# Cross-attention and quantised feed-forward on one core: residual sums of five groups by accumulating transfers

## The chip, the core and the metric

One core of a Trainium2 chip runs the kernel; the other seven are idle. The metric is the device time of one execution in microseconds. The engines are TensorE (PE, with its weight loads shown apart as PEld), VectorE (DVE), ScalarE (ACT), GpSimd (POOL) and SyncE (SP, which here only issues transfers). Each engine works through its own program in order; they meet in semaphores.

## What is computed

For 64 sequences of 64 positions, x has 128 features and the context 256:

```python
x = x + xattn(ctx_2048, layernorm(x), mask, mask, W_src, b_src, W_tgt, b_tgt, W_out, b_out)   # 8 heads of 16
x = x + ffn(layernorm(x), w_gate, w_up, w_down)

def fp4_linear(x, w):            # both sides rounded to an 8-value grid, one scale for 16 elements
    return einsum('bsk,nk->bsn', fp4_quant_dequant(x), fp4_quant_dequant(w))
# ffn: h = silu(fp4_linear(x, w_gate)) * fp4_linear(x, w_up);  fp4_linear(h, w_down)   # 128 -> 352 -> 128
```

Everything is float32. The change concerns the last sum: x after attention, called x2 here, plus the result of the down product.

## The kernel before

The 4096 rows of x are 32 tiles of 128 rows; four tiles make a group (NG = 8 groups, NT = 32 tiles), two tiles a unit (UNITS = 16). x and x2 of all tiles stay on the chip in x_all. There are two stages.

Attention runs over steps k = 0 to 8; a step works on up to five groups at once at different points of their way. x2_add (DVE, line 771) adds the output product to x_all and counts x2_ok. Every load of the kernel is issued by SP in this stage (lines 222 to 250), some small ones by ACT.

The feed-forward stage runs over tiles. Each engine's order is a hand-written loop over m (tiles) or u (units), and the loops say at which m or u each piece of work stands:

- PE (line 1316 on): at m come gate_up(m), at m % 4 == 1 the transposes of the next x group, h_transpose(m - 7), down(m - 8). down(n) of groups 0 to 5 writes d_bank, a single PSUM bank; so the first down product of group g waits until the bank of group g - 1 has been read (line 1212).
- ACT (line 665): at m come silu(m), h_inverse at even m, xqT_evac, hT_evac(m - 7), h_abs((m - 3) // 2) at odd m, and y2_abs, the magnitudes of an x group, for groups 6 and 7 at m = 8 and 19.
- DVE (line 994): at m come h_product(m), residual of group (m - 7) / 4 - 1 where that is whole and under 5, h_round(m / 2 - 2) at even m, h_max and h_reciprocal at odd m, and pieces of the x work of groups 6 and 7.
- POOL (line 454): at u come hq_unit(u - 2), h_scales(u), y_unit(u), and pieces of the x work, among them y_of for group 6 at u = 2 and for group 7 at u = 8 (the input of y2_abs). h_round writes what hq_unit scales and y_unit writes what h_abs and h_round read.

The way of a unit is thus: gate and up on PE, silu on ACT, h_product, h_max and h_reciprocal on DVE, h_inverse on ACT, y_unit on POOL, h_abs on ACT, h_round on DVE, hq_unit on POOL, h_transpose on PE, hT_evac on ACT, down on PE.

The end of a group: residual(g) for groups 0 to 4 (DVE, line 955) waits for the group's four down products, adds d_bank and x_all into one of two buffers y_out[g % 2], and counts yo_ok[g]; SP stores the buffer (store, line 213). The buffer is written again two groups later, after the store has landed (out_d). Groups 5 and 6 are split already: ACT copies the bank (down_evac, line 659), and DVE adds x2 at the very end (residual_sum, line 961). Group 7 is added by residual_last in two parts.

```python
for m in range(NT + LAG + 1):          # ACT, line 665; LAG is 7
    if m >= NT and (m - LAG - 1) % TILES == 0 and (m - LAG - 1) // TILES - 1 in D_BY_ACT:
        down_evac((m - LAG - 1) // TILES - 1)
    if m < NT:
        silu(m)
```

Of the kernel before, what the change touches and what calls it, by code (L numbers as in the profile page):

```python
# [28 lines left out]
WALL = WBLK + IP // BLK  # L29
UNITS = NT // 2  # L30
LAST_U = UNITS - 1
D_BY_ACT = (NG - 3, NG - 2)
LAG = 7
EPS = 1e-5
BIG = 1e30
# [24 lines left out]
def xattn_ffn(nc, x, ctxT, mask_pairs, mask_rows, WsT, bkvq, WtT, WoT, bo, wg, wu, wd, out):  # L60
    with ExitStack() as ctx:
# [3 lines left out]
        def sem(name):  # L65
# [81 lines left out]
        ld_ws, ld_wt, ld_b, ld_o, ld_fw, ld_mb0, ld_mb = (  # L147
            sem(n) for n in ("ld_ws", "ld_wt", "ld_b", "ld_o", "ld_fw", "ld_mb0", "ld_mb"))
        out_d = [sem(f"out_d{s}") for s in range(2)]

        c_zero, c_id, c_sel, c_head, c_bk, mb_zero, v_zero, hq_zero, w_zero, nm_ok, bo_pe, bo_ok = (
            sem(n) for n in ("c_zero", "c_id", "c_sel", "c_head", "c_bk", "mb_zero", "v_zero", "hq_zero",
# [47 lines left out]
        @block.sync  # L200
        def _(sp):
            def load_x(g):
                sp.dma_start(x_all[:, tiles(g), :], x_tiles[:, tiles(g), :]).then_inc(ld_x[g], 16)

            def load_c(g):
                past(sp, pe_v, g - 3)
                sp.dma_start(cT[g % 4][:, :, :], cT_halves[:, :, g * GT:(g + 1) * GT]).then_inc(ld_c[g], 16)

            def load_m(g):
                t = slice(g * GT, (g + 1) * GT)  # L210
                sp.dma_start(mask_bc[:, t], mask_rows[:, t].to_broadcast([P, GT])).then_inc(ld_m[g], 16)

            def store(g):
                sp.wait_ge(yo_ok[g], 1)
                sp.dma_start(out_tiles[:, tiles(g), :], y_out[g % 2][:, :, :]).then_inc(out_d[g % 2], 16)

            def store_last(part, t):
                sp.wait_ge(yo_ok[NG - 1], part)
                n = slice(NT - TILES + t.start, NT - TILES + t.stop)
                sp.dma_start(out_tiles[:, n, :], x_all[:, n, :]).then_inc(out_d[1], 16)  # L220

            load_x(0)
            load_c(0)
            sp.wait_ge(mb_zero, 1)
            for p in range(PAIRS // 2):
                load_pairs(sp, p, slice(0, TILES), ld_mb0)
            load_m(0)
            load_x(1)
            load_c(1)
            sp.wait_ge(w_zero, 2)  # L230
            for r, w in ((0, wg), (1, wu)):
                sp.dma_start(w_all[0:WP, r * WBLK // 2:(r + 1) * WBLK // 2, :].rearrange("p (r n) k -> p r (n k)", r=WR),
                             w.rearrange("(r p) k -> p r k", p=WP)).then_inc(ld_fw, 16)
            sp.dma_start(w_all[:, WBLK:WBLK + NB_H, :].rearrange("p n k -> p (n k)"), wd).then_inc(ld_fw, 16)
            load_m(1)
            load_x(2)
            sp.dma_start(woT[:, :, :], WoT.rearrange("(c p) o -> p c o", p=P)).then_inc(ld_o, 16)
            sp.dma_start(b_out[:, 0, :], bo.to_broadcast([P, D])).then_inc(ld_o, 16)
            load_c(2)
            load_x(3)  # L240
            load_m(2)
            for g in range(3, NG):
                if g == 4:
                    sp.wait_ge(pe_av, 1)
                if g + 1 < NG:
                    load_x(g + 1)
                load_m(g)
                if g > 4:
                    sp.wait_ge(pe_av, g - 4)
                load_c(g)  # L250
            for g in range(NG - 1):
                store(g)
            store_last(1, slice(0, TILES - 1))
            store_last(2, slice(TILES - 1, TILES))
            sp.wait_ge(out_d[0], 16 * (NG // 2))
            sp.wait_ge(out_d[1], 16 * (NG // 2 + 1))

        @block.gpsimd
        def _(pool):
# [186 lines left out]
            def hq_first_tile():  # L446
# [4 lines left out]
                                        sch[LAST_U % 4][:, 0:NB_H].unsqueeze(2).to_broadcast([P, NB_H, BLK]),  # L451
                                        ALU.mult).then_inc(hqt_ok[0], 1)

            for u in range(UNITS + 2):
                if 0 <= u - 2 < LAST_U - 1:
                    hq_unit(u - 2)
                if u - 2 == LAST_U - 1:
                    hq_tile(0)
                    hq_tile(1)
                if u == 5:  # L460
                    xq_of(NG - 2)
                if u < UNITS:
                    h_scales(u)
                if u < LAST_U:
                    y_unit(u)
                if u == LAST_U:
                    y_tile(0)
                    y_tile(1)
                if u == UNITS + 1:
                    hq_first_tile()  # L470
                if u == 0:
                    xq_of(NG - 3)
                if u == 1:
                    scales2_of(NG - 2)
                if u == 2:
                    y_of(NG - 2)
                if u == 5:
                    rstd2_of(NG - 1)
                if u == 6:
                    xn2_of(NG - 1)  # L480
                if u == 7:
                    scales2_of(NG - 1)
                if u == 8:
                    y_of(NG - 1)
                if u == 10:
                    xq_of(NG - 1)

        @block.scalar
        def _(act):
# [168 lines left out]

            def down_evac(g):
                act.wait_ge(pe_dn, (g + 1) * TILES)  # L660
                past(act, out_d[g % 2], 16 * (g // 2))
                nc.scalar.copy(y_out[g % 2][:, :, :].rearrange("p t d -> p (t d)"),
                               (d_bank if g == D_BY_ACT[0] else next_d)[:, :]).then_inc(d_ok, 1)

            for m in range(NT + LAG + 1):
                if m >= NT and (m - LAG - 1) % TILES == 0 and (m - LAG - 1) // TILES - 1 in D_BY_ACT:
                    down_evac((m - LAG - 1) // TILES - 1)
                if m < NT:
                    silu(m)
                if m % 2 == 0 and 0 < m < NT:  # L670
                    h_inverse(m // 2 - 1)
                if m == 0:
                    y2_abs(NG - 3)
                    av_evac(NG - 1)
                if m % TILES == 1 and on(m // TILES + 1):
                    xqT_evac(m // TILES + 1)
                if 0 <= m - LAG < NT:
                    hT_evac(m - LAG)
                if m == NT:
                    h_inverse(LAST_U)  # L680
                if m % 2 and 0 <= (m - 3) // 2 < LAST_U:
                    h_abs((m - 3) // 2)
                if m == 8:
                    y2_abs(NG - 2)
                if m == 19:
                    y2_abs(NG - 1)
                if m == 2 * LAST_U + 3:
                    abs_tile(0)
                    abs_tile(1)

        @block.vector
        def _(dve):
# [259 lines left out]
                                               scalar=FLOOR * MAGIC, in1=uh[:, t, :],  # L952
                                               op0=ALU.max, op1=ALU.subtract).then_inc(rh_ok if t else round_tile_ok, 1)

            def residual(g):
                dve.wait_ge(pe_dn, (g + 1) * TILES)
                past(dve, out_d[g % 2], 16 * (g // 2))
                nc.vector.tensor_tensor(y_out[g % 2][:, :, :], d_bank[:, :].rearrange("p (t d) -> p t d", t=TILES),
                                        x_all[:, tiles(g), :], ALU.add).then_inc(yo_ok[g], 1)

            def residual_sum(g):
                dve.wait_ge(d_ok, D_BY_ACT.index(g) + 1)
                ys = y_out[g % 2][:, :, :]
                nc.vector.tensor_tensor(ys, ys, x_all[:, tiles(g), :], ALU.add).then_inc(yo_ok[g], 1)

# [28 lines left out]
            for m in range(NT + LAG + 2):  # L994
                if m < NT:
                    h_product(m)
                if (m - LAG) % TILES == 0 and 0 <= (m - LAG) // TILES - 1 < D_BY_ACT[0]:
                    residual((m - LAG) // TILES - 1)
                if m == 0:
                    s3_round(NG - 3)  # L1000
                if m % 2 == 0 and 0 <= m // 2 - 2 < LAST_U - 1:
# [26 lines left out]
                    block_reciprocal(NG - 1)  # L1028
                if m == 21:
                    s3_round(NG - 1)  # L1030
            for g in D_BY_ACT:
                residual_sum(g)
            residual_last(slice(0, TILES - 1))
            residual_last(slice(TILES - 1, TILES))
# [2 lines left out]
        def _(pe):  # L1037
# [161 lines left out]
            def down(n):  # L1199
                g, j = n // TILES, n % TILES  # L1200
                pe.wait_ge(t_ok, t_place["h", n] + 1)
                bank = d_bank if g < NG - 2 else next_d if g == NG - 2 else last_d[j]
                if n == NT - 1:
                    pe.wait_ge(rh_ok, LAST_U)
                if j == 0:
                    if g == NG - 1:
                        pe.wait_ge(d_ok, 1)
                    elif g == NG - 2:
                        pe.wait_ge(h_ok, NT - 1)
                    elif g > 0:  # L1210
                        pe.wait_ge(yo_ok[g - 1], 1)
                    pe.wait_ge(x2_ok, NG)
                    pe.wait_ge(w_sb, 3)
                for c in range(3):
                    last = nc.tensor.matmul(bank[:, j * P:(j + 1) * P], hT[n % 2][:, c, :], wdT[:, c, :],  # L1215
                                            start=(c == 0), stop=(c == 2))
                last.then_inc(pe_dn, 1)
# [111 lines left out]
```

## Time and profile before

| | |
|---|---|
| median of 3 runs | 195.42 us (195.29 to 196.22) |
| the profiled execution: its own time | 195.18 us |
| the profiled execution: its span | 193.0 us |
| PE, PEld busy | 183.4 (95%), 141.7 (73%) |
| DVE busy | 178.9 (93%) |
| ACT busy | 130.2 (67%) |
| POOL busy | 138.2 (72%) |
| granted TensorE clock | full in every slice |

The span reaches from the first to the last instruction of the profile; 2.18 us of the execution's own time lie around it. The attention stage ends at about 107 us, where the first gate product starts; the last one is at 179 us, and the remainder is the tail. A line such as L910 is line 910 of the kernel before.

### The profile page before, as it was taken

To read this page: it belongs to the slowest core of one execution; us is meant where nothing else is said; L and a number is where in the kernel's file an instruction comes from. 1 tells how busy PE (TensorE), PEld (TensorE's weight loads), DVE (VectorE), ACT (ScalarE), POOL (GpSimd) and SP (SyncE) were. 2 spreads that over 40 slices of the span, in tenths; PEclk is the share of its full clock that TensorE was granted. 3 is DMA by queue.
4 is the path that set the end of the run, shared out by engine and by line. 5 is a ranking of instruction groups with operands and counts; after the bars stand their busy time and mean duration, and the time that the engine had idled before them with its cause. 6 is when DMAs were issued, how large, how long until landed. Compare 5 with 4: busy or idle time off the path is not lost.

```text
span 193.0 us, 5839 instructions
## 1 busy us (share of the span) xinstructions
PE 183.4 (95%) x2098; PEld 141.7 (73%) x2098; DVE 178.9 (93%) x402; ACT 130.2 (67%) x277; POOL 138.2 (72%) x205
## 2 busy tenths in 40 slices
PE   7799989999999999999999999899999999899985
PEld 7574857859768698597786776566777886677884
DVE  6679999899999999999988999999999999999992
ACT  3507889869779698796968845475565673666761
POOL 6333595576698897984928489697999985776770
PEclk9999999999999999999999999999999999999999
DMA  5799239450120000000000000000101010101005
GB/s 187 257 270 371 79 104 288 163 165 0 23 94 0 3 3 3 2 0 5 3 3 0 3 2 0 0 2 5 54 0 58 0 54 0 54 5 56 0 3 163
DMA packets 13698, 11.99 MB, mean 62 GB/s; under 512 B 790, under 2 KB 10590, under 8 KB 13670
## 3 DMA queue, kind: packets, MB, share of 16 engines
q1 hardware_dynamic: 13086, 11.23, 18.6%
q10 hardware_dynamic: 584, 0.39, 0.6%
q8 instruction: 17, 0.28, 0.6%
q14 instruction: 11, 0.09, 0.1%
HBM read 9.52 MB, written 2.10 MB: 60 GB/s over the span
## 4 chain that ended last, share of the span: by engine, by line
PE 40%; POOL 32%; issue 14%; DVE 7%; DMA 3%; ACT 2%; POOLq 1%; ACTq 0%; DVEq 0%
POOL wq_y L404 10%; POOL hq L419 8%; PE bank L1124 6%; PE bank L1112 5%; POOL sch L411 3%; PE bank L1075 3%; PE a_pair L1075 3%; PE bank L1087 3%; PE bank L1118 3%; DMA wsT<-in_WsT 3%; POOL xn L291 2%; PE bank L1061 2%; PE bank L1133 2%; PE bank L1134 2%; PE bank L1097 2%
## 5 line engine op out<-in xcount | busy, mean ns | idle before, releaser
L1215 PE MATMUL bank<-wdT,hT 128*128 128x128 f32 x186 | 26.2, 277 | 1.7 <-issue 1.6
L1180 PE MATMUL bank<-guT,xqT 128*128 128x352 f32 x64 | 24.7, 468 | 1.0 <-DVE hh L910 0.9
L1215 PEld LDWEIGHTS bank<-wdT,hT 128*128 128x128 f32 x186 | 23.2, 191 | 2.6 <-issue 2.3
L1183 PE MATMUL bank<-guT,xqT 128*128 128x352 f32 x64 | 24.2, 459 | 0.0
L404 POOL TENSOR_TENSOR wq_y<-hh,ivh 128x704 f32<-128x704 f32 x15 | 21.2, 1411 | 3.0 <-ACT ivh L651 2.4
L419 POOL TENSOR_TENSOR hq<-wq_u,sch 128x704 f32<-128x704 f32 x14 | 19.4, 1388 | 4.6 <-DVE wq_u L936 4.5
L757 DVE TENSOR_REDUCE den<-prob 128x8 f32<-128x512 f32 x32 | 19.7, 664 | 0.0
L645 ACT COPY hT<-bank 128x384 f32<-128x384 f32 x32 | 15.2, 474 | 4.1 <-PE bank L1195 4.1
L632 ACT ACTIVATE a_pair<-wq_y 128x704 f32<-128x704 f32 x15 | 11.5, 765 | 8.8 <-DVE wq_u L936 7.4
L526 ACT ACTIVATE k_bd<-bank,bk_of,head_of 128x512 f32<-128x512 f32 x15 | 11.9, 803 | 7.9 <-PE bank L1112 7.9
L1183 PEld LDWEIGHTS bank<-guT,xqT 128*128 128x128 f32 x64 | 12.1, 190 | 6.8 <-ACT mask_bc L566 0.2
L1195 PEld LDWEIGHTS bank<-ident,hq 128*128 128x128 f32 x96 | 12.0, 141 | 6.5 <-issue 3.1
L566 ACT ACTIVATE mask_bc<-bank 128x352 f32<-128x352 f32 x32 | 14.7, 459 | 2.9 <-PE bank L1180 2.6
L1195 PE MATMUL bank<-ident,hq 128*128 128x128 f32 x96 | 15.9, 274 | 0.8 <-POOL hq L442 0.6
L910 DVE TENSOR_TENSOR hh<-bank,mask_bc 128x352 f32<-128x352 f32 x32 | 15.9, 497 | 0.3 <-ACT mask_bc L566 0.3
L1124 PE MATMUL bank<-wsT,cT 128*128 128x128 f32 x128 | 16.1, 277 | 0.0
L1112 PE MATMUL bank<-cT,wsT 128*128 128x512 f32 x32 | 15.1, 595 | 0.6 <-DMA wsT<-in_WsT 0.6
L1124 PEld LDWEIGHTS bank<-wsT,cT 128*128 128x128 f32 x128 | 15.0, 192 | 0.5 <-DVE q_m L731 0.4
L508 ACT COPY val<-bank 64x256 f32<-64x256 f32 x32 | 11.7, 365 | 5.3 <-PE bank L1124 5.0
L918 DVE TENSOR_REDUCE amh<-hh 128x44 f32<-128x748 f32 x16 | 14.9, 929 | 0.4
L291 POOL TENSOR_SCALAR xn<-x_all,nm,rs 128x128 f32<-128x128 f32 x32 | 14.0, 453 | 0.8
L700 DVE BATCH_NORM_STATS2 st<-x_all 128x6 f32<-128x128 f32 x64 | 13.6, 275 | 0.9 <-DMA x_all<-in_x 0.6
(144 smaller groups left out, 507.4 us busy)
## 6 DMA issues: line engine op xcount, KB each, us to landing
cT<-in_ctxT SPq DMA_DIRECT2D x8, 512.0 KB, 6.1
x_all<-in_x SPq DMA_DIRECT2D x8, 256.0 KB, 6.7
mask_bc<-in_mask_rows SPq DMA_DIRECT2D x8, 256.0 KB, 6.7
out_y<-mask_bc SPq DMA_DIRECT2D x7, 256.0 KB, 2.2
wsT<-in_WsT ACTq DMA_DIRECT2D x1, 256.0 KB, 4.9
out_y<-x_all SPq DMA_DIRECT2D x1, 192.0 KB, 2.0
w_all<-in_wg SPq DMA_DIRECT2D x1, 176.0 KB
w_all<-in_wu SPq DMA_DIRECT2D x1, 176.0 KB
```

The source lines that it names most:

```text
L291: last = nc.gpsimd.tensor_scalar(xn2[:, j * NB_X:(j + 1) * NB_X, :].rearrange("p n k -> p (n k)"), x_all[:, n, :], nm2[:, n:n + 1], rs2[:, ...
L404: nc.gpsimd.tensor_tensor(yh[i][:, :, :], hh[i][:, :, 0:BLK], ivh[i][:, :].unsqueeze(2).to_broadcast([P, 2 * NB_H, BLK]), ALU.mult).then_i ...
L419: nc.gpsimd.tensor_tensor(hq[i][:, :, 0:I].rearrange("p t (n k) -> p t n k", k=BLK), rh[i][:, :, :].rearrange("p (t n) k -> p t n k", t=2) ...
L645: nc.scalar.copy(hT[n % 2][:, :, :].rearrange("p c t -> p (c t)"), t_bank[place % 2][:, 0:IP]).then_inc(t_ok, 1)
L757: nc.vector.tensor_reduce(den[:, :, p, :], prob[g % 2][p][:, :, :].rearrange("r j (e s) -> r j e s", e=2), AX.X, ALU.add).then_inc(sum_ok, 1)
L910: nc.vector.tensor_tensor(hh[u % 2][:, t * NB_H:(t + 1) * NB_H, 0:BLK], gu_bank[(2 * n + 1) % 3][:, 0:I].rearrange("p (n k) -> p n k", k=BLK),
L1112: last = nc.tensor.matmul(w1[:, :], wsT[:, c, 0:D], cT[g % 4][:, c, :], start=(c == 0), stop=(c == 1))
L1124: last = nc.tensor.matmul(w0[:, j * P:(j + 1) * P], cT[g % 4][:, c, j * P:(j + 1) * P], wsT[:, c, D:2 * D], start=(c == 0), stop=(c == 1))
L1180: nc.tensor.matmul(gu_bank[2 * n % 3][:, 0:I], xqT[g % 2][:, t], guT[:, 0, :], start=True, stop=True).then_inc(pe_g, 1)
L1183: nc.tensor.matmul(gu_bank[(2 * n + 1) % 3][:, 0:I], xqT[g % 2][:, t], guT[:, 1, :], start=True, stop=True).then_inc(pe_u, 1)
L1195: last = nc.tensor.transpose(t_bank[place % 2][:, c * P:(c + 1) * P], hq[u % 2][:, n % 2, c * P:(c + 1) * P], ident[:, :])
L1215: last = nc.tensor.matmul(bank[:, j * P:(j + 1) * P], hT[n % 2][:, c, :], wdT[:, c, :], start=(c == 0), stop=(c == 2))
```

## The change

For groups 0 to 4 (SUMS_BY_DMA = 5) three things take the place of residual(g) and its store. SP stores x2 of the group from x_all straight into the output, as soon as x2_ok says so. ACT copies the down bank into y_out[g % 2] (down_evac, at m = 4g + 12, ahead of silu(m)), and the copy frees the bank for PE. POOL issues, at the start of its loop body for u = 2g + 6 and ahead of hq_unit, a transfer from y_out[g % 2] into the output that adds (accum_op), after it has waited for the landing of the x2 store and for the copy. The buffer is free again when that transfer has landed (add_d). Groups 5 to 7 are as before.

```diff
-D_BY_ACT = (NG - 3, NG - 2)
+SUMS_BY_DMA = NG - 3
 # SP
-            for g in range(NG - 1):
+            for g in range(SUMS_BY_DMA):
+                sp.wait_ge(x2_ok, g + 1)
+                sp.dma_start(out_tiles[:, tiles(g), :], x_all[:, tiles(g), :]).then_inc(x2_out[g], 16)
+            for g in range(SUMS_BY_DMA, NG - 1):
                 store(g)
...
 # POOL
+            def add_down(g):
+                pool.wait_ge(x2_out[g], 16)
+                pool.wait_ge(d_ok, g + 1)
+                nc.gpsimd.dma_start(out_tiles[:, tiles(g), :], y_out[g % 2][:, :, :], accum_op=ALU.add).then_inc(add_d[g % 2], 16)
             for u in range(UNITS + 2):
+                if u % 2 == 0 and 0 <= u // 2 - 3 < SUMS_BY_DMA:
+                    add_down(u // 2 - 3)
                 if 0 <= u - 2 < LAST_U - 1:
                     hq_unit(u - 2)
 # ACT
             def down_evac(g):
                 act.wait_ge(pe_dn, (g + 1) * TILES)
-                past(act, out_d[g % 2], 16 * (g // 2))
+                past(act, add_d[g % 2], 16 * (g // 2))
                 nc.scalar.copy(y_out[g % 2][:, :, :].rearrange("p t d -> p (t d)"),
-                               (d_bank if g == D_BY_ACT[0] else next_d)[:, :]).then_inc(d_ok, 1)
+                               (d_bank if g < NG - 2 else next_d)[:, :]).then_inc(d_ok, 1)
             for m in range(NT + LAG + 1):
-                if m >= NT and (m - LAG - 1) % TILES == 0 and (m - LAG - 1) // TILES - 1 in D_BY_ACT:
+                if (m - LAG - 1) % TILES == 0 and 0 <= (m - LAG - 1) // TILES - 1 < NG - 1:
                     down_evac((m - LAG - 1) // TILES - 1)
 # DVE
-            def residual(g):
-                dve.wait_ge(pe_dn, (g + 1) * TILES)
-                past(dve, out_d[g % 2], 16 * (g // 2))
-                nc.vector.tensor_tensor(y_out[g % 2][:, :, :], d_bank[:, :].rearrange("p (t d) -> p t d", t=TILES),
-                                        x_all[:, tiles(g), :], ALU.add).then_inc(yo_ok[g], 1)
...
-                if (m - LAG) % TILES == 0 and 0 <= (m - LAG) // TILES - 1 < D_BY_ACT[0]:
-                    residual((m - LAG) // TILES - 1)
...
-            for g in D_BY_ACT:
+            for g in range(SUMS_BY_DMA, NG - 1):
                 residual_sum(g)
 # PE, first down product of a group
                     if g == NG - 1:
-                        pe.wait_ge(d_ok, 1)
+                        pe.wait_ge(d_ok, NG - 2)
                     elif g == NG - 2:
                         pe.wait_ge(h_ok, NT - 1)
                     elif g > 0:
-                        pe.wait_ge(yo_ok[g - 1], 1)
+                        pe.wait_ge(d_ok, g)
```

## Rows read from the trace of the kernel before

**Rows 1.** Busy time by stretch: stretch, its length, then busy us of each engine

```profile
core 0: us, PE busy (x) PEld busy (x) DVE busy (x) ACT busy (x) POOL busy (x), PEclk, DMA share, GB/s
130.00:150.00 20.00, 19.26 (x117) 15.02 (x116) 19.59 (x38) 11.95 (x28) 17.94 (x23) 1.00 0.10 28
170.00:184.00 14.00, 13.97 (x92) 11.31 (x91) 13.60 (x23) 9.10 (x21) 10.37 (x12) 1.00 0.07 21
```

**Rows 2.** Timeline of PE: start us, us, engine, line, op, count, [idle before]

```profile
134.32 0.49 PE L1195 MATMUL bank<-ident,hq 128*128 128x128 f32 x3
135.47 0.91 PE L1215 MATMUL bank<-wdT,hT 128*128 128x128 f32 x6 [0.66 <-issue]
...
144.45 0.49 PE L1195 MATMUL bank<-ident,hq 128*128 128x128 f32 x3
145.03 0.91 PE L1215 MATMUL bank<-wdT,hT 128*128 128x128 f32 x6
...
153.94 0.49 PE L1195 MATMUL bank<-ident,hq 128*128 128x128 f32 x3
154.27 0.85 PE L1215 MATMUL bank<-wdT,hT 128*128 128x128 f32 x6
154.96 0.76 PE L1180 MATMUL bank<-guT,xqT 128*128 128x352 f32 x2
...
163.55 0.49 PE L1195 MATMUL bank<-ident,hq 128*128 128x128 f32 x3
164.99 0.91 PE L1215 MATMUL bank<-wdT,hT 128*128 128x128 f32 x6 [0.96 <-issue]
```

**Rows 3.** Timeline of DVE

```profile
87.63 0.68 DVE L775 TENSOR_TENSOR x_all<-bank,x_all 128x512 f32<-128x512 f32 x1
...
131.49 0.69 DVE L796 SCALAR_TENSOR_TENSOR r<-a,u 128x512 f32<-128x512 f32 x1
...
134.69 0.68 DVE L958 TENSOR_TENSOR mask_bc<-bank,x_all 128x512 f32<-128x512 f32 x1
...
155.33 0.46 DVE L910 TENSOR_TENSOR hh<-bank,mask_bc 128x352 f32<-128x352 f32 x1
...
159.95 1.75 DVE L796 SCALAR_TENSOR_TENSOR r<-a,u 128x512 f32<-128x512 f32 x1
```

**Rows 4.** POOL: busy time of its full stretch, one line's durations, its timeline

```profile
134.42:155.59 21.17, 20.01 (x25) 1.00 0.11 34
...
L281 POOL TENSOR_TENSOR rs<-ve,minus_half x8: 1007/1019/1031, 38.9 to 139.3; 128x4 f32<-128x4 f32 x8
...
134.42 1.39 POOL L419 TENSOR_TENSOR hq<-wq_u,sch 128x704 f32<-128x704 f32 x1 [0.99 <-DVE wq_u L936]
...
152.74 1.06 POOL L325 TENSOR_TENSOR y<-xn,iv 128x512 f32<-128x512 f32 x1
...
155.77 1.39 POOL L404 TENSOR_TENSOR wq_y<-hh,ivh 128x704 f32<-128x704 f32 x1 [0.18 <-ACT ivh L651]
...
159.73 1.43 POOL L404 TENSOR_TENSOR wq_y<-hh,ivh 128x704 f32<-128x704 f32 x1 [0.30 <-ACT ivh L651]
```

**Rows 5.** Timeline of ACT

```profile
134.44 0.76 ACT L632 ACTIVATE a_pair<-wq_y 128x704 f32<-128x704 f32 x1 [1.29 <-DVE wq_u L936]
135.13 0.45 ACT L566 ACTIVATE mask_bc<-bank 128x352 f32<-128x352 f32 x1
...
153.88 0.61 ACT L550 ACTIVATE a<-y 128x512 f32<-128x512 f32 x1
154.40 0.44 ACT L566 ACTIVATE mask_bc<-bank 128x352 f32<-128x352 f32 x1
...
163.96 0.76 ACT L632 ACTIVATE a_pair<-wq_y 128x704 f32<-128x704 f32 x1 [2.00 <-DVE wq_u L936]
...
182.05 0.59 ACT L662 COPY mask_bc<-bank 128x512 f32<-128x512 f32 x1
```

**Rows 6.** SP's output stores: issue ns min/median/max, first and last start, landing

```profile
L215 SPq DMA_DIRECT2D out_y<-mask_bc x7: 372/372/862, 135.4 to 188.8; - x7
...
DMA to landing us min/median/max: 2.2/2.2/2.7
```

More of the change, by code:

```diff
@@ L149, in xattn_ffn @@
         out_d = [sem(f"out_d{s}") for s in range(2)]
+        add_d = [sem(f"add_d{s}") for s in range(2)]
+        x2_out = [sem(f"x2_out{g}") for g in range(SUMS_BY_DMA)]
         c_zero, c_id, c_sel, c_head, c_bk, mb_zero, v_zero, hq_zero, w_zero, nm_ok, bo_pe, bo_ok = (
@@ L254, in _ @@
             store_last(2, slice(TILES - 1, TILES))
-            sp.wait_ge(out_d[0], 16 * (NG // 2))
-            sp.wait_ge(out_d[1], 16 * (NG // 2 + 1))
+            sp.wait_ge(add_d[0], 16 * 3)
+            sp.wait_ge(add_d[1], 16 * 2)
+            sp.wait_ge(out_d[0], 16)
+            sp.wait_ge(out_d[1], 16 * 3)
         @block.gpsimd
@@ L953, in h_round_tile @@
                                                op0=ALU.max, op1=ALU.subtract).then_inc(rh_ok if t else round_tile_ok, 1)
-            def residual(g):
-                dve.wait_ge(pe_dn, (g + 1) * TILES)
-                past(dve, out_d[g % 2], 16 * (g // 2))
-                nc.vector.tensor_tensor(y_out[g % 2][:, :, :], d_bank[:, :].rearrange("p (t d) -> p t d", t=TILES),
-                                        x_all[:, tiles(g), :], ALU.add).then_inc(yo_ok[g], 1)
             def residual_sum(g):
-                dve.wait_ge(d_ok, D_BY_ACT.index(g) + 1)
+                dve.wait_ge(d_ok, g + 1)
                 ys = y_out[g % 2][:, :, :]
```

## The prediction

> **What bounds the kernel now.** I read the stretch table first, for the feed-forward stage alone, since every part of the change that costs or saves an engine's time lies there [rows 1]. The reader is to see two full engines: between 130 and 150 us VectorE (DVE) is busy 19.6 of 20 us and TensorE (PE) 19.3, ScalarE (ACT) only 12. Then the PE timeline [rows 2]. Its instructions stand in fixed steps: three transposes take 0.33 us to the next start (153.94 to 154.27), the six down products 0.69 (154.27 to 154.96). Longer steps are stalls. Just ahead of the down products that open a new group the step is 1.15 instead of 0.33 (group 1, 134.32 to 135.47: 0.82 lost), 0.58 (group 2, 144.45 to 145.03: 0.25 lost), 0.33 (group 3, nothing lost) and 1.44 (group 4, 163.55 to 164.99: 1.11 lost). These wait for the residual of the group before: it starts at 134.69, takes 0.68 and ends at 135.37, and PE starts 0.10 later [rows 3]. So the waits that the change aims at cost 0.82 + 0.25 + 1.11 = 2.2 us in all. Then the GpSimd (POOL) timeline [rows 4]: from the hq product at 134.42 until 155.59 it holds 20.0 us of work in 21.17, and what is left are the gaps of under 0.1 us between neighbours. The first wait for another engine is the 0.18 ahead of 155.77. POOL is thus full for 21 us in the middle of the stage, although it is the third busiest over the span. Then ACT [rows 5], whose order matters more than its share.
>
> **The change, part by part.**
>
> x2 stored in attention: five 256 KB stores on SP. In SP's program they stand behind every load, so they hold back no load, and SP issued nothing else until the output stores; an issue takes 0.37 us of SP and the transfer lands in 2.2 us [rows 6]. Cost 0; what hides it is the time between the last x2 of these groups (87.63, 0.68 us) [rows 3] and the first add (after 135 us). Without that cover POOL would wait for the landing at the first add, up to 2.2 us.
>
> Residual off DVE: five instructions of 0.68 us, 3.4 us of DVE. Worth what the rest lets DVE keep, see below.
>
> Down bank copied by ACT: five copies at 0.59 us, the duration of the one copy of this form and size that ACT does already [rows 5], 2.95 us on an engine with 8 us in 20 free [rows 1]. But each stands in ACT's program at m = 12, 16, 20, 24, 28, behind the magnitude step h_abs of m - 1 and ahead of the silu of m. PE's first down product of the next group, the silu, and through it the product on DVE are queued behind it.
>
> POOL issues five accumulating DMAs, at the start of u = 6, 8, 10, 12, 14, each ahead of an hq product. No row of before shows POOL issuing a DMA. I call its cost on POOL c. Bounds: below, 0.37 us, what SP spends on the same transfer; above, 2.2 us, as if POOL were held until the landing [rows 6]. Nothing excludes an addition dearer than a plain store, but POOL need not wait for it. Between these I take c = 1.0 by the nearest POOL row: its tensor_tensor on 4 elements per partition, almost no data, still takes 1.0 us, so that software of this sort on POOL costs about that [rows 4]. By a page alone: the Trainium skill (DMA: Bandwidth & Descriptors, Specifications) gives about 1 us to the first byte for a DMA issued from GpSimd against 0.6 from SP; by that estimate c is at most about 1 and the sum the one below or less. No row here shows it.
>
> Now the path. *m = 12.* ACT's h_abs starts at 134.44 and the silu behind it at 135.13 [rows 5]; the copy takes that place, ends at 135.72, and down(4) starts at 135.82 against 135.47. The wait of 0.82 is not removed but grows by 0.35: the residual's 135.37 was earlier than ACT can be.
>
> *m = 20.* The adds of u = 6 and u = 8 both lie inside POOL's full stretch (ahead of its second and its fourth hq product), so all of POOL's work behind them is 2c later. Its y product for the last x group (152.74, 1.06 us, ends 153.80) then ends at 153.80 + 2c. ACT's y2_abs waits for exactly this (it starts at 153.88 today), and behind it stand copy and silu. The copy starts at 154.40 + 2c, ends at 154.99 + 2c, and down(12) starts at 155.09 + 2c against 154.27: PE is 0.82 + 2c late, where today there was no stall at all. What was early in between (DVE 0.6 us per residual saved) is lost in the same place: silu(20) starts some 0.52 after the copy, ends at 155.36 + 2c, so the DVE product that starts at 155.33 today comes at about 155.4 + 2c.
>
> *m = 24.* From there DVE runs without a gap, 0.1 + 2c behind today. ACT's h_abs, which waits for DVE's second rounding and starts at 163.96, comes at 164.06 + 2c, the copy 0.69 later at 164.75 + 2c, its end 165.34 + 2c, down(16) at 165.44 + 2c against 164.99: late by 0.45 + 2c.
>
> One thing can take 1.06 off this. Two rounding instructions of the x work are alike in form but take 0.69 and 1.75 us; the long one (159.95) started 0.22 us after POOL's y product (159.73) and was over only after POOL's had ended [rows 3, 4]. The Trainium skill (SBUF — State Buffer, Who interferes with whom) has the rule for it: a VectorE instruction with two SBUF inputs and a GpSimd instruction that reads SBUF exclude each other, and the second to issue is blocked. By that rule the trace agrees (1.75 against 0.69). The third add, at u = 10, pushes POOL's y product: POOL's program from 155.77 on would have it at about 159.0 + 3c with today's steps, or 160.0 + 2c at c = 1, against DVE's 160.05 + 2c. If it slips behind, DVE isn't blocked, and down(16) is late by 0.45 - 1.06 + 2c = -0.61 + 2c.
>
> *m = 28 and the tail.* Copy and adds of the last groups fall where POOL is busy 10.4 of 14 us and ACT 9.1 (170 to 184 us) [rows 1]: I cost them at nothing; if that cover were gone, c each. The tail (last residuals, two stores) is as before.
>
> Sum at c = 1.0: +2.45 if DVE is still blocked, +1.39 if not. The two starts are 0.05 us apart, so I take the middle, +1.9. Against the profiled execution, 193.0 us of span and 2.18 around it: 195.18 + 1.9 = 197.1. The median of the three runs is 0.24 above that execution, so for timed runs 197.2.
>
> **The rivals.** A measurement of this kernel tells 0.5% (1 us) from no change.
>
> *Forecast: POOL pays for the issues,* c of 1.0 give or take 60% (0.6 to 1.6: the dearest of POOL's own rows here, 1.4 for 704 elements a partition, is inside): -0.6 + 1.2 to 0.45 + 3.2, 195.8 to 199.0. For it: POOL's 21 us without a gap.
>
> *The issue is cheap,* c about 0.37 or below. The sum is -0.61 to +0.45, plus 0.74: 195.3 to 196.4, no change. For it: SP's 0.37. The Trainium skill (DMA: Bandwidth & Descriptors, Anatomy of one DMA) says that most of the fixed cost of a GpSimd DMA is the write's receipt and descriptor generation is small; by that rule this rival is the case. No row here shows it.
>
> *The other side, faster: the three waits vanish.* It needs c near 0 and a copy that is in time, so that neither y2_abs nor h_abs holds it. Then 2.2 us of stalls go and PE runs at its pace: 195.2 - 2.2 = 193.0. It decides at m = 20: only if y2_abs starts by about 153.1, 0.8 earlier than today. For it: DVE has 1.8 us less to do by then. Against it: POOL, not DVE, is full there.
>
> *POOL is held until the data has landed,* c = 2.2: -0.61 + 4.4 to 0.45 + 4.4, 199.0 to 200.0. Against it: SP isn't held (0.37 against 2.2).
>
> **How the numbers follow.** Forecast 0.56, held until landed 0.06, cheap issue 0.24, waits vanish 0.14. The first two are slower by over 0.5% (but for a corner of the first, set off by one of the cheap case), 0.62 together; 0.24 within 0.5%; 0.14 faster. The range leaves out the faster case and the dearest issue: from 195.0, the low end of the cheap case and some tenths for the tail, to 199.4, the high end of the forecast and part of the fourth case. The forecast's own range is 195.8 to 199.0.
>
> **What would show each step.** POOL: five DMA issues and the start-to-start time they take; the y product of the last x group 2c later than 152.74. ACT: copies at m = 12 and 20, the second behind y2_abs. PE: the step ahead of down(12) about 1.1 + 2c less what PE was already late instead of 0.33, and no residual on DVE. DVE: gaps around 155 to 157, where it had none. I am wrong if down(12) starts without a stall, if POOL's issues cost under 0.4 us, or if DVE stays without gaps while the time falls.

## The result, and the profile after

The changed kernel takes 197.5 us (median of 4 runs, 197.36 to 198.26) against 195.35 for the kernel before in the same session (195.28 to 196.22). The ratio is 1.0112 with a 95% interval of 1.0085 to 1.0138: slower, by about 2.15 us. The profiled execution took 197.51 us with a span of 195.6, against 195.18 and 193.0: 2.33 and 2.6 more. TensorE's granted clock is full in both.

The stretch table of the kernel after, over the stretches of [rows 1]:

```profile
core 0: us, PE busy (x) PEld busy (x) DVE busy (x) ACT busy (x) POOL busy (x), PEclk, DMA share, GB/s
130.00:150.00 20.00, 17.92 (x110) 13.88 (x109) 17.98 (x35) 12.14 (x28) 18.18 (x21) 1.00 0.13 15
170.00:184.00 14.00, 14.00 (x89) 11.16 (x88) 12.82 (x21) 9.40 (x22) 12.26 (x12) 1.00 0.35 40
```

Both engines that were full have lost: PE from 19.26 to 17.92 busy, DVE from 19.59 to 17.98. A part of DVE's fall is the work taken from it; PE's is not, since its work is the same. The PE timeline of the kernel after, the rows that answer to [rows 2], says where PE stands (L1201 are the transposes, L1221 the down products):

```profile
134.39 0.49 PE L1201 MATMUL bank<-ident,hq 128*128 128x128 f32 x3
135.88 0.91 PE L1221 MATMUL bank<-wdT,hT 128*128 128x128 f32 x6 [1.00 <-issue]
...
143.30 0.55 PE L1201 MATMUL bank<-ident,hq 128*128 128x128 f32 x3 [0.52 <-POOL hq L426]
...
145.54 0.49 PE L1201 MATMUL bank<-ident,hq 128*128 128x128 f32 x3
146.58 0.91 PE L1221 MATMUL bank<-wdT,hT 128*128 128x128 f32 x6 [0.55 <-issue]
...
153.86 0.55 PE L1201 MATMUL bank<-ident,hq 128*128 128x128 f32 x3 [0.39 <-POOL hq L426]
...
156.10 0.49 PE L1201 MATMUL bank<-ident,hq 128*128 128x128 f32 x3
157.99 0.91 PE L1221 MATMUL bank<-wdT,hT 128*128 128x128 f32 x6 [1.39 <-issue]
...
166.90 0.49 PE L1201 MATMUL bank<-ident,hq 128*128 128x128 f32 x3
167.60 0.91 PE L1221 MATMUL bank<-wdT,hT 128*128 128x128 f32 x6 [0.21 <-issue]
```

Read by the first down product of each group against [rows 2], PE is behind by 0.41 us (135.88), 1.55 (146.58), 3.72 (157.99) and 2.61 (167.60). The last of these is the span's 2.6: from the first down product of group 4 to the end PE's distance stays. The stall of 1.39 us stands where the kernel before had none, and PE now waits twice for POOL's hq product, which it never did in this stretch.

A product of POOL without an issue ahead of it, in the kernel before, and then the POOL timeline of the kernel after with its two first adding issues (L464 is the DMA issue, L426 the product, L418 the scale step behind it):

```profile
140.26 1.39 POOL L419 TENSOR_TENSOR hq<-wq_u,sch 128x704 f32<-128x704 f32 x1
141.73 0.36 POOL L411 TENSOR_SCALAR sch<-amh 128x44 f32<-128x44 f32 x1
```

```profile
140.31 1.51 POOL L464 DMA_DIRECT2D out_y<-mask_bc  x1
141.38 1.86 POOL L426 TENSOR_TENSOR hq<-wq_u,sch 128x704 f32<-128x704 f32 x1
143.33 0.37 POOL L418 TENSOR_SCALAR sch<-amh 128x44 f32<-128x44 f32 x1
...
151.04 1.34 POOL L464 DMA_DIRECT2D out_y<-mask_bc  x1
151.92 1.89 POOL L426 TENSOR_TENSOR hq<-wq_u,sch 128x704 f32<-128x704 f32 x1
153.91 0.36 POOL L418 TENSOR_SCALAR sch<-amh 128x44 f32<-128x44 f32 x1
...
155.69 1.06 POOL L332 TENSOR_TENSOR y<-xn,iv 128x512 f32<-128x512 f32 x1
```

The record of an issue overlaps that of the product behind it, so its price is read from start to start. From the issue to the scale step behind the product, 140.31 to 143.33, are 3.02 us; without an issue the product alone takes 1.47 to that step (140.26 to 141.73). The issue costs 1.55 us, the second one (2.87) 1.40. The product is recorded with 1.86 us instead of 1.39, but it begins at 141.38, while the issue is recorded until 141.82, and it ends 1.42 us after that. So the product need not be slower: a product that is held until the issue is over gives the same lines, and the half microsecond must not be counted twice. The y product of the last x group starts 2.95 us later than in [rows 4], 155.69 instead of 152.74: 1.55 + 1.40.

What this does on ACT, the rows that answer to [rows 5], and on DVE, in the kernel after (L646 is h_abs, L564 y2_abs, L676 the copy, L580 the silu; L924 is DVE's product):

```profile
134.50 0.76 ACT L646 ACTIVATE a_pair<-wq_y 128x704 f32<-128x704 f32 x1 [1.29 <-DVE wq_u L950]
135.20 0.58 ACT L676 COPY mask_bc<-bank 128x512 f32<-128x512 f32 x1
...
145.20 0.76 ACT L646 ACTIVATE a_pair<-wq_y 128x704 f32<-128x704 f32 x1 [0.84 <-POOL wq_y L411]
145.90 0.58 ACT L676 COPY mask_bc<-bank 128x512 f32<-128x512 f32 x1
...
156.78 0.63 ACT L564 ACTIVATE a<-y 128x512 f32<-128x512 f32 x1 [0.25 <-POOL y L332]
157.32 0.57 ACT L676 COPY mask_bc<-bank 128x512 f32<-128x512 f32 x1
157.78 0.47 ACT L580 ACTIVATE mask_bc<-bank 128x352 f32<-128x352 f32 x1
...
166.23 0.76 ACT L646 ACTIVATE a_pair<-wq_y 128x704 f32<-128x704 f32 x1 [0.50 <-DVE wq_u L950]
```

```profile
146.93 0.69 DVE L795 TENSOR_REDUCE am<-xn 128x32 f32<-128x512 f32 x1 [1.57 <-POOL xn L298]
...
158.28 0.53 DVE L924 TENSOR_TENSOR hh<-bank,mask_bc 128x352 f32<-128x352 f32 x1 [2.48 <-ACT mask_bc L580]
...
162.31 0.94 DVE L806 SCALAR_TENSOR_TENSOR u<-a,y 128x512 f32<-128x512 f32 x1
163.28 0.69 DVE L810 SCALAR_TENSOR_TENSOR r<-a,u 128x512 f32<-128x512 f32 x1
```

The chain is whole in these lines: POOL's late y product (155.69, 1.06 us) releases ACT's magnitudes at 156.78, the copy (157.32) and the silu (157.78) are queued behind them, and DVE has stood idle for 2.48 us when the silu releases its product at 158.28, 2.95 later than in [rows 3]. The rounding L810 takes 0.69 here where it took 1.75 in [rows 3]. DVE has one more gap, 1.57 us at 146.93, for the x work that POOL does behind its first issue.

### The profile page after: what moved, and what is told of

The parts are those of the page before. It is cut to its first block, busy times and chain, and to the rows that moved or that the text cites. A ratio compares the mean times of both kernels' runs of the same rounds, so it can differ in the third digit from the quotient of the medians.

```text
span 195.6 us, 5850 instructions
## 1 busy us (share of the span) xinstructions
PE 183.6 (94%) x2098; PEld 141.3 (72%) x2098; DVE 176.5 (90%) x397; ACT 132.9 (68%) x282; POOL 145.4 (74%) x210
## 3 DMA queue, kind: packets, MB, share of 16 engines
q0 software_dynamic: 2640, 1.31, 6.4%
## 4 chain that ended last, share of the span: by engine, by line
PE 53%; POOL 21%; issue 13%; DVE 7%; DMA 2%; ACT 2%; POOLq 0%; ACTq 0%; DVEq 0%
PE bank L1130 6%; POOL wq_y L411 5%; PE bank L1118 5%; PE bank L1221 5%; POOL hq L426 3%; PE bank L1186 3%; PE bank L1189 3%; PE bank L1081 3%; PE bank L1201 3%; PE a_pair L1081 3%; PE bank L1093 3%; PE bank L1124 3%; POOL xn L298 2%; PE bank L1067 2%; DMA wsT<-in_WsT 2%
## 5 line engine op out<-in xcount | busy, mean ns | idle before, releaser
L1221 PE MATMUL bank<-wdT,hT 128*128 128x128 f32 x186 | 26.2, 277 | 3.3 <-issue 3.2
L1221 PEld LDWEIGHTS bank<-wdT,hT 128*128 128x128 f32 x186 | 23.2, 191 | 4.4 <-issue 4.0
L426 POOL TENSOR_TENSOR hq<-wq_u,sch 128x704 f32<-128x704 f32 x14 | 21.8, 1559 | 1.7 <-DVE wq_u L950 1.6
L580 ACT ACTIVATE mask_bc<-bank 128x352 f32<-128x352 f32 x32 | 14.7, 460 | 7.6 <-PE bank L1186 7.5
L924 DVE TENSOR_TENSOR hh<-bank,mask_bc 128x352 f32<-128x352 f32 x32 | 16.2, 506 | 3.6 <-ACT mask_bc L580 2.8
L1201 PEld LDWEIGHTS bank<-ident,hq 128*128 128x128 f32 x96 | 11.9, 141 | 7.9 <-issue 2.8
L1201 PE MATMUL bank<-ident,hq 128*128 128x128 f32 x96 | 15.9, 275 | 1.7 <-POOL hq L426 1.1
L646 ACT ACTIVATE a_pair<-wq_y 128x704 f32<-128x704 f32 x15 | 11.5, 766 | 6.6 <-DVE wq_u L950 3.4
```

The costliest lines, as they stand in the source:

```text
L426: nc.gpsimd.tensor_tensor(hq[i][:, :, 0:I].rearrange("p t (n k) -> p t n k", k=BLK), rh[i][:, :, :].rearrange("p (t n) k -> p t n k", t=2) ...
L924: nc.vector.tensor_tensor(hh[u % 2][:, t * NB_H:(t + 1) * NB_H, 0:BLK], gu_bank[(2 * n + 1) % 3][:, 0:I].rearrange("p (n k) -> p n k", k=BLK),
L1201: last = nc.tensor.transpose(t_bank[place % 2][:, c * P:(c + 1) * P], hq[u % 2][:, n % 2, c * P:(c + 1) * P], ident[:, :])
```

## The experiments

The theory was: two causes, ACT's order (the copy behind the magnitude step) and POOL's price for each issue. The rivals were that the adding, not the issue, is dear, that the x2 stores disturb something, and that the idea of freeing the bank by ACT is at fault whoever sums. Every ratio is against the kernel before, run on the same chip.

**1. No work for POOL.** SP stores the copied bank plainly, so that nobody adds x2; ACT's copies stay.

```diff
 # SP, behind the x2 stores
+            for g in range(SUMS_BY_DMA):
+                sp.wait_ge(x2_out[g], 16)
+                sp.wait_ge(d_ok, g + 1)
+                sp.dma_start(out_tiles[:, tiles(g), :], y_out[g % 2][:, :, :]).then_inc(add_d[g % 2], 16)
 # POOL
-                if u % 2 == 0 and 0 <= u // 2 - 3 < SUMS_BY_DMA:
-                    add_down(u // 2 - 3)
```

> The changed kernel with the five adding transfers of POOL replaced by plain stores that SP issues (the x2 store is overwritten, so the output of groups 0 to 4 lacks x2). Copies and their place on ACT stay. Theory (POOL's issue costs about 1.5 us each, two of them on the way of y2_abs, and ACT's order costs on top): c falls to 0, the y product of the last x group starts at about 152.7 as in the kernel before, down(12) is still late by some 0.8 us against the kernel before, and the time is that of before -0.6 to +0.5 us, 194.8 to 195.9. Rival (the copies in ACT's order alone cost the 2 us): about 197.5, as the changed kernel. Rival (DVE was the bound, POOL's issue hid its gain): 193.0 to 193.5.

195.9 us, ratio 1.0035 (1.0004 to 1.0066), span 193.4: the upper end of the expectation. PE's stalls of the copies remain, at down(4), down(12) and down(16):

```profile
135.75 0.91 PE L1223 MATMUL bank<-wdT,hT 128*128 128x128 f32 x6 [1.00 <-issue]
...
154.94 0.91 PE L1223 MATMUL bank<-wdT,hT 128*128 128x128 f32 x6 [0.61 <-issue]
...
165.33 0.91 PE L1223 MATMUL bank<-wdT,hT 128*128 128x128 f32 x6 [0.98 <-issue]
```

Without POOL's part 1.6 us of the loss are gone, but nothing is gained: ACT's order alone eats what the change was to free.

**2. POOL issues and nothing else.** The kernel before, with POOL issuing the finished plain stores of groups 0 to 4 at the places of the adds.

```diff
+            def pool_store(g):
+                pool.wait_ge(yo_ok[g], 1)
+                nc.gpsimd.dma_start(out_tiles[:, tiles(g), :], y_out[g % 2][:, :, :]).then_inc(pool_d[g % 2], 16)
             for u in range(UNITS + 2):
+                if u % 2 == 0 and 0 <= u // 2 - 3 < NG - 3:
+                    pool_store(u // 2 - 3)
```

> The kernel before with one thing changed: the plain output stores of groups 0 to 4 are issued by POOL, at the places where the changed kernel has its adds; residual on DVE, no x2 stores, no copies. Theory: an issue costs POOL 1.4 to 1.5 us whether it adds or not; y2_abs starts 2.9 us late, the product of tile 20 on DVE 2.5 us late, the rounding of the x work isn't blocked any more (-1.06), and the time is 1.2 to 1.8 us over that of before: 196.6 to 197.2. Rival (adding makes the issue dear, a plain one costs POOL about 0.4): 195.3 to 195.7, and the issue takes under 0.6 us on POOL.

195.77 us, ratio 1.0039 (1.0008 to 1.0069), span 193.5. This expectation fell: it gave a plain issue the price of an adding one. The rival's issue of under 0.6 us did not come either. POOL's timeline of this kernel:

```profile
140.08 1.03 POOL L459 DMA_DIRECT2D out_y<-mask_bc  x1
141.13 1.40 POOL L422 TENSOR_TENSOR hq<-wq_u,sch 128x704 f32<-128x704 f32 x1
142.63 0.37 POOL L414 TENSOR_SCALAR sch<-amh 128x44 f32<-128x44 f32 x1
```

The first plain issue takes 1.05 us to the next start, the later ones 0.83; it does not overlap the hq product behind it, which takes 1.40. So the overlap and the longer record of the product come with the adding. The rest is paid back on DVE: its product of tile 20 starts at 156.55, 1.22 us later than in [rows 3], but the rounding behind it is no longer blocked (0.69 instead of 1.75). The first down product of group 4 comes at 165.50, only 0.51 late.

**3. The copies earlier.** The change, with ACT's copy one piece earlier: ahead of the magnitude step instead of behind it.

```diff
-                if (m - LAG - 1) % TILES == 0 and 0 <= (m - LAG - 1) // TILES - 1 < NG - 1:
+                if (m - LAG - 1) % TILES == 0 and SUMS_BY_DMA <= (m - LAG - 1) // TILES - 1 < NG - 1:
                     down_evac((m - LAG - 1) // TILES - 1)
...
+                if (m - LAG) % TILES == 0 and 0 <= (m - LAG) // TILES - 1 < SUMS_BY_DMA:
+                    down_evac((m - LAG) // TILES - 1)
                 if m % 2 and 0 <= (m - 3) // 2 < LAST_U:
```

> The changed kernel with each copy of groups 0 to 4 moved one step ahead in ACT's program: ahead of h_abs (and of y2_abs) of the tile before, where ACT waits anyway. POOL's adds stay. Theory: the copy is in time, down(4), down(8), down(12) and down(16) wait for nothing or only for what hq transposes cost; the hq products behind POOL's adds still hold PE at about 143.3 and 153.9 us. Step by step down(16) comes 1.9 us earlier than in the changed kernel: 195.6, 195.3 to 196.0. Rival (POOL is the whole cause, ACT's order none): within 0.4 us of the changed kernel's 197.5. Rival (ACT's order is the whole cause): 193.0 to 193.7.

196.57 us, ratio 1.0074 (1.0034 to 1.0114), span 194.8: 0.9 better than the change, 0.6 above the upper end of what was expected. In PE's timeline the waits for the bank are gone, and these two are the only ones that it marks between 130 and 175 us:

```profile
143.57 0.55 PE L1203 MATMUL bank<-ident,hq 128*128 128x128 f32 x3 [1.60 <-POOL hq L426]
...
154.15 0.55 PE L1203 MATMUL bank<-ident,hq 128*128 128x128 f32 x3 [0.97 <-POOL hq L426]
```

Both stand behind an adding issue. What the expectation lacked: the rounding of u (L808) is now the blocked one, 1.44 us where the kernel after had 0.94 and an undisturbed one takes 0.63, and this execution's stage began 0.28 later.

**4. Both: copies earlier, SP stores plainly.**

> Both at once: copies ahead of h_abs, plain stores by SP in place of POOL's adds (the output of groups 0 to 4 lacks x2). Theory: the three waits for the down bank (2.2 us) go and nothing takes their place but DVE's product of tile 22, still behind the long rounding: 193.3 to 193.9. Rival (DVE or POOL is full anyway and the waits are only where it shows): 194.5 to 195.4.

193.93 us, ratio 0.9926 (0.9911 to 0.9941), span 191.8: the upper end of the expectation. Between 130 and 175 us PE's timeline marks one wait, 0.35 us at 161.89, for DVE. This is what the idea is worth if the sum were free: 1.6 us by the medians (195.49 less 193.93), not the whole 2.2 us of the three waits. With the copies early, POOL's adds cost 2.6 us by the medians (196.57 against 193.93). The spans differ by 3.0 (194.8 against 191.8), but 0.3 of that lies ahead of the feed-forward stage, which began at 108.04 in the one execution and at 107.75 in the other.

**5. The x2 stores alone,** added to the kernel before, each landed ahead of the group's store.

```diff
+            for g in range(NG - 3):
+                sp.wait_ge(x2_ok, g + 1)
+                sp.dma_start(out_tiles[:, tiles(g), :], x_all[:, tiles(g), :]).then_inc(x2_out[g], 16)
```

> The kernel before plus the five x2 stores on SP during attention (written over later by the full sums). Theory: they cost nothing, the time is that of before within 0.3 us; the transfers land in 2 to 5 us each and nobody waits. Rival (their traffic slows the attention stage): the first gate product starts over 0.3 us later than in the kernel before and the time is 195.8 or more.

195.43 us, ratio 1.0014 (0.9990 to 1.0037): no difference. That rival falls. One of its signs did show: the first gate product of the profiled execution starts at 108.12 instead of 107.69. But that execution is 0.4 us longer than the one of the kernel before while the medians agree, and the changed kernel, with the same stores, starts it at 107.77.

**6. The change without the adding:** the same five issues at the same places, plain.

```diff
-                nc.gpsimd.dma_start(out_tiles[:, tiles(g), :], y_out[g % 2][:, :, :], accum_op=ALU.add).then_inc(add_d[g % 2], 16)
+                nc.gpsimd.dma_start(out_tiles[:, tiles(g), :], y_out[g % 2][:, :, :]).then_inc(add_d[g % 2], 16)
```

> The changed kernel with the adding taken out of POOL's five transfers (plain stores over the x2 stores, so that the output of groups 0 to 4 lacks x2). Theory (an adding issue holds POOL 1.4 to 1.5 us, a plain one 0.8 to 1.05, as in the run where POOL issued the plain stores): the y product of the last x group starts at 154.5 instead of 155.7, down(12) comes 1.0 to 1.2 us earlier than in the changed kernel, and the time is 196.0 to 197.0, the upper end if DVE's rounding of the x work is blocked by POOL's product again. Rival (the adding costs only in the memory, not on POOL): the y product at 155.7 and 197.5.

196.3 us, ratio 1.0050 (1.0036 to 1.0064), span 194.3. The issue group and POOL's queue in this kernel, and then the same two in the kernel after (issue ns min/median/max; packets, MB, share of 16 engines):

```profile
q0 software_dynamic: 400, 1.31, 1.7%
...
L464 POOL DMA_DIRECT2D out_y<-mask_bc x5: 808/813/1030, 140.3 to 177.2; - x5
...
DMA to landing us min/median/max: 2.6/2.6/3.0
```

```profile
q0 software_dynamic: 2640, 1.31, 6.4%
...
L464 POOL DMA_DIRECT2D out_y<-mask_bc x5: 1321/1328/1509, 140.3 to 178.6; - x5
...
DMA to landing us min/median/max: 4.4/4.6/5.8
```

The adding makes 2640 packets of 400 for the same 1.31 MB, holds POOL 0.5 us longer (the same half microsecond by which the record of the product behind it is longer), and lands in 4.6 us instead of 2.6. Down(12) comes at 156.94, 1.05 earlier than in the kernel after. The adding by itself is 1.2 us of the loss.

**7. Early copies, DVE sums from the copy.** The other half of the idea: ACT frees the bank in time, and DVE adds x2 to the copy where the residual stood. The cut below is DVE's part; ACT's copies are placed as in experiment 3.

```diff
             def residual(g):
-                dve.wait_ge(pe_dn, (g + 1) * TILES)
-                past(dve, out_d[g % 2], 16 * (g // 2))
-                nc.vector.tensor_tensor(y_out[g % 2][:, :, :], d_bank[:, :].rearrange("p (t d) -> p t d", t=TILES),
-                                        x_all[:, tiles(g), :], ALU.add).then_inc(yo_ok[g], 1)
+                residual_sum(g)
```

> The kernel before with only the bank freed by ACT: copies of groups 0 to 4 ahead of h_abs of the tile before, DVE adds x2 from the copy where the residual stood, SP stores as before; no x2 stores, nothing on POOL. Theory: PE's waits for the down bank go (0.82, 0.25, 1.11), DVE keeps its load, so that its products hold PE in places: 194.0 to 194.8. Rival (an addition with both inputs in SBUF is blocked by POOL's products, which run without a gap there): a sum takes up to 2 us instead of 0.65, and the time is 195.2 or more.

198.59 us, ratio 1.0162 (1.0146 to 1.0179): the dearest kernel of the study, 3.8 us above the upper end of the expectation. DVE's sums of groups 0 to 3 in its timeline:

```profile
134.93 1.66 DVE L963 TENSOR_TENSOR mask_bc<-mask_bc,x_all 128x512 f32<-128x512 f32 x1
...
145.47 0.70 DVE L963 TENSOR_TENSOR mask_bc<-mask_bc,x_all 128x512 f32<-128x512 f32 x1
...
154.69 1.26 DVE L963 TENSOR_TENSOR mask_bc<-mask_bc,x_all 128x512 f32<-128x512 f32 x1
...
166.05 1.66 DVE L963 TENSOR_TENSOR mask_bc<-mask_bc,x_all 128x512 f32<-128x512 f32 x1
```

The residual that reads the bank takes 0.68 [rows 3]; the same sum with both inputs in SBUF takes 0.70 when POOL lets it and up to 1.66 when not. The Trainium skill (SBUF — State Buffer, Who interferes with whom) has both halves: two SBUF inputs meet GpSimd's reads, one input does not. The rows agree (0.68 from the bank, 1.66 from the copy). POOL is held in turn: its product behind the first of these sums takes 1.50 us instead of 1.06. Through DVE's late reciprocal and ACT's inverse the loss comes to PE, whose longest waits here are for ACT's hT copies (1.34 us at 138.68 and 1.51 at 169.80). The rival that was on record for this run is what happened.

**8. Sums put off to where engines idle.** Five buffers; POOL sums groups 0 and 1 at u = 12 and 14, DVE groups 2 and 3 at m = 25 and 29, group 4 at the end.

```diff
+        SUMS_BY_POOL = {12: 0, 14: 1}
+        SUMS_BY_DVE = {25: 2, 29: 3}
```

> As the run before, with five copy buffers, so that the sums can wait: groups 0 and 1 are added by POOL at u = 12 and 14, groups 2 and 3 by DVE at m = 25 and 29, group 4 by DVE in the tail with groups 5 and 6. Theory (what counts is that nothing is added to POOL or DVE before tile 24): near the run in which nobody adds (193.9), 193.9 to 194.7, and 0.3 to 0.9% under the kernel before. Rival (DVE and POOL have no room after tile 24 either, or the stores of the tail crowd the last ones): 195.0 or more.

195.77 us, ratio 1.0014 (0.9991 to 1.0037): about 1 us above the theory; the rival holds. The first of POOL's sums with the product behind it, and what DVE does beside them:

```profile
167.35 1.28 POOL L460 TENSOR_TENSOR mask_bc<-mask_bc,x_all 128x512 f32<-128x512 f32 x1
168.58 1.84 POOL L422 TENSOR_TENSOR hq<-wq_u,sch 128x704 f32<-128x704 f32 x1
```

```profile
168.09 1.09 DVE L974 TENSOR_TENSOR mask_bc<-mask_bc,x_all 128x512 f32<-128x512 f32 x1
```

POOL's sum takes 1.28 us, and the next hq product 1.84 instead of 1.39. Together that is as much as an adding issue costs, but the 0.45 on the product goes with the collision of experiment 7: DVE's own sum of two SBUF inputs starts during POOL's sum, takes 1.09 us, and runs into the start of the product. It is the same with the second pair (DVE at 176.88, 1.07 us; POOL's product at 177.37, 1.83). In experiment 7 such a product is 1.83 us long too, beside a DVE sum and with no sum of POOL's ahead of it. No run has a sum of POOL's without one of DVE's beside it. PE waits 0.99 us for a later hq product at 182.88.

**9. All adds late:** experiment 3 with five buffers and the adds at u = 10 to 14, behind POOL's full stretch.

```diff
+ADD_AT = {0: 10, 1: 11, 2: 12, 3: 13, 4: 14}
```

> The same five adding transfers as in the changed kernel, moved: early copies, five copy buffers, and POOL issues the adds at the start of u = 10, 11, 12, 13, 14, behind its stretch without a gap. Theory (it is the place, not the number, that costs): y_of of the last x group ends at 153.8 as in the kernel before, PE has no stall at the two hq transposes at about 143 and 154, and what five issues of 1.4 us cost over POOL's slack after 157 us shows as smaller stalls after 165 us: 194.6 to 195.6, 2 to 3 us under the changed kernel. Rival (each issue costs wherever it stands): 196.5 or more, as with early copies alone.

195.69 us, ratio 1.0006 (0.9980 to 1.0033), 0.1 above the expectation. The same five adds cost 0.9 us less than in experiment 3 (196.57). PE still waits 0.26 and 1.06 us for POOL, at 166.38 and 183.51: POOL's later stretch has no room for five.

**10 and 11. One add, two adds.** The edits are long; only the table of places is shown. The kernel before with only group 3 changed (copy early, add at u = 12), then groups 0 and 3 (u = 11 and 13). The other groups keep their residual on DVE. Groups 0 and 3 are those whose residual held PE longest (0.82 and 1.11 us) [rows 2].

```diff
+ADD_AT = {3: 12}             # 10
+ADD_AT = {0: 11, 3: 13}      # 11
```

> The kernel before with only group 3 treated as in the change (x2 store, early copy on ACT, one add by POOL at u = 12, where POOL has gaps); the residuals of groups 0, 1, 2 and 4 stay on DVE. Theory: the longest stall (1.11 us ahead of down(16)) goes, DVE is 0.6 us ahead, POOL's issue is covered; PE's last product comes 1.1 earlier, the tail is bound by DVE and gains about 0.6 to 0.9: 194.5 to 194.9. Rival (POOL's issue or DVE's lag gives it back): 195.2 or more.

> As the run before for groups 0 and 3, the adds at u = 11 and 13. Theory: the stall of 0.82 ahead of down(4) goes as well, but DVE's product of tile 20 stays tied to y2_abs, so that only 0.4 of it is kept: 194.1 to 194.7, under the run before by 0.2 to 0.5. Rival (the second issue, nearer to the tail, holds POOL's last hq products): 195.0 or more.

With one: 194.74 us, ratio 0.9975 (0.9946 to 1.0005), as expected but not clear of no change. With two: 193.95 us, ratio 0.9912 (0.9879 to 0.9944; by the medians, 193.95 to 195.42, the gain is 0.8%), a little better than expected and 3.5 us better than the change. POOL's timeline of the second:

```profile
164.63 1.52 POOL L464 DMA_DIRECT2D out_y<-mask_bc  x1
165.80 1.78 POOL L426 TENSOR_TENSOR hq<-wq_u,sch 128x704 f32<-128x704 f32 x1
...
173.22 1.33 POOL L464 DMA_DIRECT2D out_y<-mask_bc  x1
174.12 1.86 POOL L426 TENSOR_TENSOR hq<-wq_u,sch 128x704 f32<-128x704 f32 x1
```

An add costs POOL here what it costs in the change. PE waits for none of them: between 130.1 and 186 us the one wait that its timeline marks is 0.22 us for DVE, at 164.13. The profiled execution of this kernel was the longest of its eight, 195.86, with some 2 us more in attention, which the edit does not touch; so only its steps are read.

## Why the prediction held, and which term was off

The parts laid side by side, as medians in us (the kernel before 195.35 to 195.49):

| | sum on DVE as before | copy at its place in the change | copy one piece earlier |
|---|---|---|---|
| SP stores plainly | 195.4 | 195.9 | 193.93 |
| POOL stores plainly | 195.77 | 196.3 | not run |
| POOL adds | | 197.5 | 196.57 |

- **m = 12, ACT's order.** Predicted +0.35 for down(4) behind h_abs and the copy. Measured 0.41, of which 0.07 was there already at 134.39: 0.34. Experiment 3 shows the cause: with the copy ahead of h_abs the wait is gone.
- **c, POOL's price of an issue: the term that was mis-sized.** It was taken as 1.0 us; the two that count cost 1.55 and 1.40, 2.95 instead of 2.0. The nearest row, a small product of 1.0 us, had about the size of a plain issue (1.05 and 0.83, experiments 2 and 6); nothing shows that the two have a common cause, so that this was in part luck. That an addition can be dearer stood in the text as not excluded, but got no price. It is about 0.5 us each. The estimate of at most about 1 that stood beside it was too low for the adding issue as well.
- **m = 16: left out.** The prediction has no step for down(8), which comes 1.55 us late. POOL's first issue delays the hq product (PE waits 0.52 us at 143.30) and the product that h_abs waits for (0.84 at 145.20), and the copy stands behind h_abs. DVE, which the prediction had 0.6 us early per residual until tile 20, had already lost that lead at 146.93. The sum is not touched by it, since at m = 20 the y product is later than either.
- **m = 20.** Predicted: down(12) late by 0.82 + 2c and DVE's product at 155.4 + 2c. With the measured 2.95 that is 3.77 and 158.35; measured 3.72 and 158.28. The step ahead of down(12) was to be 1.1 + 2c less PE's own lateness; 4.05 less 2.16 (transposes at 156.10 for 153.94) is 1.89, and it is 1.89.
- **m = 24.** Two branches were left open and the middle between them taken. The unblocked one came true: L810 takes 0.69, started at 163.28, and POOL's y product of that unit follows at 163.56. The prediction's own comparison gives this branch as soon as c is put in as measured: POOL's product at about 159.0 + 4.3 = 163.3 (2.95 and some 1.4 for the third issue), DVE's rounding at 160.05 + 2.95 = 163.0. It gives -0.61 + 2.95 = 2.34; measured 2.61. The difference is L806, 0.94 us instead of 0.63: it starts at 162.31, before the hq product behind the third add has ended (160.82, 1.88 us, so 162.70).
- **The sum.** +1.9 was forecast, 2.33 measured by the execution's own time. Two errors ran against each other: c too low took 0.95 away, and the half of 1.06 us kept for a blocked rounding put 0.53 back. That 197.2 lies so near 197.5 is partly luck. The upper end of the forecast's own range was also added up wrong: 195.18 + 3.65 is 198.8, not 199.0.
- **x2 stores at nothing:** shown by experiment 5. The landing was 3.9 us, not 2.2, well inside the cover.
- **m = 28 and the tail at nothing:** down(16) is 2.61 late and the span 2.6.
- **The rivals.** Cheap issue: fallen, 0.8 to 1.5 us each. Held until landed: fallen, the issues are recorded for 1.3 to 1.5 us and the data lands after 4.6. Waits vanish: it needed issues near zero and copies in time; experiment 4 makes both and reaches 193.93, where 193.0 had been given.
- **POOL and the landing.** POOL is free long before the landing (an issue of 0.8 to 1.0 us and 2.6 to the landing for a plain store, 1.3 to 1.5 and 4.6 for an adding one), so most of the time to the landing is not POOL's. That much of the Trainium skill (DMA: Bandwidth & Descriptors, Anatomy of one DMA) the rows bear out. It also calls descriptor generation small, from which the cheap issue followed; what an issue takes from POOL is not small here: 0.83 to 1.05 us for a plain 256 KB store, 1.4 to 1.55 for an adding one.

Open: what in the adding holds POOL half a microsecond longer. The packets are more than six times as many, but no run separates their number from the addition itself. Nor was it tried whether the copy early with POOL's plain stores, which leaves the sum undone, would stand midway.

## What to carry to other kernels

A copy that frees a PSUM bank helps only if it stands in its engine's program ahead of whatever that engine waits for. Price a transfer issued by POOL by what POOL is doing at that place: five adds, two of them in its full stretch, cost 2.6 us with the copies in time; two adds in its emptier stretch turned the same idea into a gain of 0.9%. And take the work off only where its wait is long: two of the five residuals held most of the 2.2 us (no run moved two others, so how much the choice of groups is worth is not shown).

## What the runs showed of the chip that was not expected

- An adding transfer of 256 KB issued by POOL: 1.51 us the first, 1.33 the later ones, against 1.03 and 0.81 for a plain one; the record of the product behind it overlaps the issue's by 0.35 to 0.46 and is longer by about as much; landing 4.6 us against 2.6; 528 packets each against 80 (2640 and 400 by five).
- The first issue of a kernel by POOL costs 0.2 us more than the others, plain or adding.
- The collision of DVE and POOL costs POOL time too: with a DVE sum of two SBUF inputs beside it, a POOL product takes 1.83 or 1.84 us instead of 1.39, another 1.50 instead of 1.06 (experiments 7 and 8).
- The same DVE sum of two SBUF inputs takes from 0.70 to 1.66 us by what POOL does beside it, and 0.68 with one input in PSUM.
